# The last batch's self-attention, token tile by token tile, in a post-norm decoder layer

## What was changed

In the last batch the score stream first makes the near scores (first 128 keys) of all heads for the first token tile, a quad of heads with 128 queries each in a tile, and then the near and far scores of the second token tile. The attention stream goes through all heads of the first token tile, then of the second, and transposes and projects a quad of heads of one token tile at a time. `norm1` and `scale1` are split into one of each token tile; those of the first come ahead of the second tile's second transpose. Near tiles of the second token tile are not masked (all of their keys are allowed). As the projection weights are used twice, slices 3 to 7 are kept whole in the low part of the query/key/value weights once the last rotations have read it; slices 0 to 2 stay in the three slots. All eight query pairs have to be held at once: pairs 4, 5 and 7 go to the halves of `q_T` whose queries have been used, pair 6 to `xT_s`. `ORDER` is a new merge of the streams.

```diff
@@ score_ops
+    if b == B - 1:
+        ops = [("near", i) for i in range(QUADS)]
+        for i in range(QUADS):
+            ops += [("near", QUADS + i), ("far", i)]
+        return [(kind, b, i, 0) for kind, i in ops]
@@ mix_ops
-    return [(kind, b, i, 0) for kind, i in ops] + [("norm1", b, 0, 0), ("scale1", b, 0, 0)]
+    ops = [(kind, b, i, 0) for kind, i in ops]
+    close = [[(kind, b, 0, t) for kind in ("norm1", "scale1")] for t in range(TT)]
+    if b < B - 1:
+        return ops + close[0]
+    at = ops.index(("turn", b, QUADS + 1, 0))
+    return ops[:at] + close[0] + ops[at:] + close[1]
@@ ORDER
-    "rrrrrmsmrrrssmmmrsrsmsmmmsmscrmmmsmrmmrmmmmrcmmmmmcrssmsmmcmmmrccmmmmcmmccrrmmcrrcmsmmrmmscmsxrrsxsmsxmmx"
-    "mxsrmmrmmsxmxxmxsmsmxxrmmxsxsmxrrxmmmxmxxmxmmsxxmmxxxxxxrrxxmmxmmxmxrmcmxsmsxsmmsxrmxmsnmrcxmmscxmnxmssxm"
-    "mnrmrnxxmmxmxmnmxrxxssxsxrxmrmxmxxxmrxmmxxxrmxxxxmmmxxsmxnnxxsmomnxmmxxsoonmmsmrmxncrmcmsmcnxsmmmxnrxrmnn"
-    "sxmsrmxmxxmmmxsnmxnxxmxxsmsmxmsxxmommxxmmxxmmxmxxmxxxnoxxmmxxmmxnxoxmmmxmcxyncxyxcxynxynyxxxxnyyyxxxnxyxx"
-    "nyxyyxyxynyoxxyyxyxyyyxyyoxxyxyxyxyxxyyxynxxyxyynxyonnnonnnoooonnnonnnnonn")
+    "rrrrrmsmrrrssmrsmmrsmmsmmmsscrmmmsmrmmrmmmmrmmsmcmsmcsmmmmmrmmmmcmmrccmmmrrccccrrmmmsrcmmscsxrsmrxssmmmxm"
+    "rxmsxmsmmmsrrmsxxmmxmmxsmsrrxxmxmmmmmxxmxmrmxxxmxsxrrxmxmxmmxxxmxmmxmxsxxmsxsrxmmxcrmssxsxmmmrrcxcmmxrnmx"
+    "nssxsmmmmmnmsxmxmxsxmmrmxxnmxxnxxmmrxxmrxxrxxmmmmxmxxxxxsmrxxmxxxnmmrmxmxnsrxcmxmrmrosnmxcmxnoxmmsscmsmmx"
+    "msxmxxmsxmomxxxxsmmxxosmmxmxsxxxmmxxxxxxxmsxxmmmxxxnmmmnxmmmxncxmnxmxnmmxyxcyyycnxxxxnxyyxyxxxxyyxnoyyyyx"
+    "xyxyoonxyyyxnxyyxyyxxyxoyyxnxxyyyxyxnyxnxynxnyxxnynnyonnooonnnnonnnonnnnonno")
@@ queries, kept weights
+        def mix_at(b, i):
+            return (i % PAIRS, i // PAIRS) if b == B - 1 else divmod(i, 2)
+        def queries(b, j):
+            if b < B - 1 or j < 4:
+                return q_T[:, j % 4].rearrange("p h (t q) -> p h t q", t=TT)
+            if j == 6:
+                return xT_s[:].rearrange("p h (t q) -> p h t q", t=TT)
+            first, step = {4: (0, 1), 5: (2, 1), 7: (0, 2)}[j]
+            return q_T[:, first:first + step + 1:step, :, 0:P].rearrange("p t h q -> p h t q")
...
+            def keep_wo(j):
...
+                sp.dma_start(wq_lo[:, :, kept_cols(j)].bitcast(F32),
+                             wo_parts[j].rearrange("p (a n) -> p a n", a=2)).then_inc(wo_kept[kept(j)], 16)
@@ near (TensorE)
+                if b == B - 1:
+                    t, i = divmod(j, QUADS)
+                    wait_for(pe, "rotated", b, 2 * i + 2)
+                    for a in range(2):
+                        ins = mm(ps[:, a * T:(a + 1) * T].rearrange("p (h q) -> p h q", h=2), k_T[:, i // 2, 0:P],
+                                 queries(b, 2 * i + a)[:, :, t, :], start=True, stop=True)
+                    ins.then_inc(filled, 1)
+                    return
@@ mix (TensorE)
-                j, t = divmod(i, 2)
+                j, t = mix_at(b, i)
...
+                n = QUADS * t + j // 2 if b == B - 1 else j
+                if (b, "near", n) in masked_at:
+                    wait_for(pe, "causal", b, masked_at[b, "near", n])
+                else:
+                    wait_for(pe, "expd", b, tile_at[b, "near", n])
@@ projection of the last batch (TensorE)
+            def proj_last(i):
+                b = B - 1
+                t, quad = divmod(i, QUADS)
+                wait_for(pe, "attn_lo", b, i)
+                if i == 0:
+                    wait_for(pe, "ln1", b - 1, 0)
+                elif quad == 0:
+                    wait_for(pe, "ln1", b, 0, t - 1)
+                x_of = [a[:, i % 2].rearrange("p a (h q) -> p (a h) q", h=2) for a in (a_hi, a_lo)]
+                for j in (2 * quad, 2 * quad + 1):
...
+                    for m in range(2):
+                        for p, (x, w) in enumerate(((0, 0), (0, 1), (1, 0))):
+                            ins = mm(acc[:, t, :], x_of[x][:, 2 * (j % 2) + m], w_of[:, w, m, :],
+                                     start=(j == 0 and m == 0 and p == 0),
+                                     stop=(j == PAIRS - 1 and m == 1 and p == 2), skip_group_check=True)
+                ins.then_inc(sig["projected", 0], 1)
@@ norm1 (VectorE)
-            def norm1(b):
-                wait_for(dve, "projected", b, PAIRS - 1)
+            def norm1(b, t):
+                wait_for(dve, "projected", b, QUADS * (t + 1) - 1 if b == B - 1 else PAIRS - 1)
...
-                layer_norm(0, range(TT), do, done, h)
+                layer_norm(0, group(b, t), do, done, h)
@@ causal (GpSimd)
+                if (b, kind, i) not in masked_at:
+                    return
...
+                if kind == "near" and b == B - 1:
+                    p, heads = p_near[:, i % NEAR].rearrange("p a (h q) -> p (a h) q", h=2), 4
```

More of the change, by code:

```diff
@@ L188 @@
        "attn_first": PAIRS, "attn": PAIRS, "attn_T": 2 * PAIRS, "attn_lo": PAIRS, "projected": PAIRS,
-       "ln1": 8, "rstd1": 1, "k_hi": 2, "k_lo": 2, "xv": 1}
-PER_GROUP = {"ln2": 10, "rstd2": 1, "y1_bias": 1, "quant_y": 7, "quant_o": 7, "y_T": 1, "o_T": 1, "query": 2,
+       "k_hi": 2, "k_lo": 2, "xv": 1}
+PER_GROUP = {"ln1": 8, "rstd1": 1, "ln2": 10, "rstd2": 1, "y1_bias": 1, "quant_y": 7, "quant_o": 7, "y_T": 1, "o_T": 1, "query": 2,
              "q_hi": 2, "q_lo": 2, "xmax": 4 * XPAIRS, "n_hi": 2, "n_lo": 2, "xsum": 2 * XPAIRS, "xexp": 2 * XPAIRS,
@@ L291, in build_decoder @@
         mask_hi, mask_lo = x_hi, x_lo
-        ident_r = wq_hi[:, 0, 0:P]
+        ident_r = wq_hi[:, 0, NH * HD:NH * HD + P]
         spare = xp_T[:].rearrange("p j k m q -> p (j k m q)").rearrange("p (s c n) -> p s c n", s=PIECES - PLAIN, c=CK)
@@ L319, in build_decoder @@
         w1_in, w1_hi_done, w1_lo_done = sem("w1_in"), sem("w1_hi_done"), sem("w1_lo_done")
+        wo_kept = [sem(f"wo_kept{i}") for i in range(PIECES)]
         wo_in = [sem(f"wo_in{i}") for i in range(WO_SLOTS)]
@@ L361, in wait_filled, with kept, kept_cols @@
                 eng.wait_ge(filled, where[kind, b, i, t, k] + 1)
-        tiles = [(k, i) for k, _, i, _ in score_ops(0)]
-        tile_at = {t: n for n, t in enumerate(tiles)}
+        tile_at, masked_at = {}, {}
+        for b in range(B):
+            tiles = [(k, i) for k, _, i, _ in score_ops(b)]
+            tile_at |= {(b, *t): n for n, t in enumerate(tiles)}
+            masked = [t for t in tiles if b < B - 1 or t[0] == "far" or t[1] < QUADS]
+            masked_at |= {(b, *t): n for n, t in enumerate(masked)}
+        def mix_at(b, i):
[7 more added lines that the diff above has]
+            return q_T[:, first:first + step + 1:step, :, 0:P].rearrange("p t h q -> p h t q")
+        def kept(j):
+            return PIECES - 1 if j == WO_SLOTS else j - WO_SLOTS - 1
+        def kept_cols(j):
+            return slice(2 * C * kept(j), 2 * C * (kept(j) + 1))
         def released(key):
@@ L372, in released @@
                 "rot": ("roped", 3 * i + 2), "val": ("values", 0),
-                "near": ("capped", tile_at.get(("near", i))), "far": ("capped", tile_at.get(("far", i))),
+                "near": ("capped", tile_at.get((b, "near", i))), "far": ("capped", tile_at.get((b, "far", i))),
                 "mix": (("attn_first", "attn")[(i or 0) % 2], (i or 0) // 2), "turn": ("attn_T", 2 * i + 1), "ctx_k": ("k_lo", 1), "ctx_v": ("xv", 0),
@@ L419, in load_wo @@
                     sp.dma_start(wo_s[:, slot].rearrange("p a m c -> p (a m c)").bitcast(F32), wo_parts[j]).then_inc(wo_in[slot], 16)
+            def keep_wo(j):
+                if kept(j) == PIECES - 1:
+                    wait_filled(sp, "rot", B - 1, 0)
+                    wait_filled(sp, "val", B - 1)
+                else:
+                    wait_filled(sp, "rot", B - 1, 2 * kept(j) + 2)
+                for n in range(PIECES):
+                    sp.wait_ge(piece_lo[n], 2)
+                for slot in range(WO_SLOTS):
+                    sp.wait_ge(wo_out[slot], 16 * len(range(slot, PAIRS, WO_SLOTS)))
+                sp.dma_start(wq_lo[:, :, kept_cols(j)].bitcast(F32),
+                             wo_parts[j].rearrange("p (a n) -> p a n", a=2)).then_inc(wo_kept[kept(j)], 16)
             def store_wo(j):
@@ L502, in _ @@
                     swap_halves(b, i)
+                    if b == B - 1 and i and i % 2 == 0:
+                        keep_wo(WO_SLOTS + i // 2)
+                elif kind == "mix" and b == B - 1 and i == 0:
+                    keep_wo(WO_SLOTS)
                 elif kind == "rot" and i == 2 * PLAIN - 1:
@@ L517, in _ @@
                         load_wo(0, i + WO_FLAT)
-                elif kind == "proj" and PAIRS <= b * PAIRS + i + WO_SLOTS < B * PAIRS:
+                elif kind == "proj" and PAIRS <= b * PAIRS + i + WO_SLOTS < (B - 1) * PAIRS + WO_SLOTS:
                     load_wo(*divmod(b * PAIRS + i + WO_SLOTS, PAIRS))
@@ L613, in far @@
                 wait_for(pe, "rotated", b, 2 * i + 2)
+                if b == B - 1:
```

(101 more changed lines are left out.)

## The computation

```python
qkv = x @ Wqkv                        # xq, xk rotated; 2 key/value heads for 16 query heads
logits = 30 * tanh(xq @ xk.T * SCALE / 30)
scores = softmax(where(causal, logits, -1e30))
x = layernorm(x + (scores @ xv) @ Wo)

q = w8a8_linear(x, wq, bq)            # q = round(x / s), s = max|x| / 127 of each token
k, v = ctx @ wk.T + bk, ctx @ wv.T + bv
o = softmax(q @ k.T / 4 + mask) @ v   # 16 heads of 16
x = layernorm(x + w8a8_linear(o, wo, bo))

mask = top4(softmax(x @ Wr.T + br))   # of 16 blocks
x = layernorm(x + (gelu(x @ W1.T) * mask) @ W2.T)
```

## Where the time went without the edit

| | |
|---|---|
| time, median of 3 runs | 385.34 us (384.92 to 386.81) |
| the profiled execution's own time | 383.44 us |
| its span | 381.7 us |
| TensorE (PE) busy | 359.9 us, 94% |
| VectorE (DVE) busy | 264.2 us, 69% |
| ScalarE (ACT) busy | 212.3 us, 56% |
| GpSimd (POOL) busy | 149.3 us, 39% |
| mean granted TensorE clock | 0.979 |

### Profiler output for the unedited kernel

One profiled execution on the slowest core, in us unless ns is written; L12 is line 12 of the kernel. 1 busy time (PEld: TensorE's weight loads), 2 busy tenths in 40 slices (PEclk: granted clock), 3 DMA queues, 4 the chain that ended last, 5 costly groups with the idle time before them and its releaser, 6 DMA issues. The chain is left out here.

```text
span 381.7 us, 7921 instructions
## 1 busy us (share of the span) xinstructions
PE 359.9 (94%) x2670; PEld 309.2 (81%) x2670; DVE 264.2 (69%) x816; ACT 212.3 (56%) x428; POOL 149.3 (39%) x165
## 2 busy tenths in 40 slices
PE   8999999999999999999999999999999857999894
PEld 7778899769897887898978898988878646898683
DVE  1997886775797878758992687666786876804723
ACT  1478794166649626765777634567993123473240
POOL 4787759664633234632523243243412210100101
PEclk9999999999999999999999999999999976999988
DMA  7964476874434436371443126461240033000000
GB/s 281 359 225 137 140 274 205 227 204 113 126 77 133 140 90 201 96 194 58 111 114 110 37 88 198 102 147 58 79 159 31 4 85 78 17 17 2 2 27 27
DMA packets 30727, 45.56 MB, mean 119 GB/s; under 512 B 3776, under 2 KB 21472, under 8 KB 30688
## 3 DMA queue, kind: packets, MB, share of 16 engines
q1 hardware_dynamic: 24688, 40.08, 34.2%
q10 hardware_dynamic: 6000, 4.98, 5.0%
HBM read 26.31 MB, written 5.24 MB: 83 GB/s over the span
## 5 line engine op out<-in xcount | busy, mean ns | idle before, releaser
L1565 POOL TENSOR_TENSOR a_lo<-a_flat,a_hi 128x512 fp32r<-128x512 f32 x32 | 41.5, 1297 | 27.8 <-ACT a_flat L941 27.8
L1554 POOL TENSOR_TENSOR q_T<-q_T,rope_s 128x512 f32<-128x512 f32 x24 | 30.8, 1289 | 50.5 <-DMA rope_s<-rope_t 50.3
L663 PE MATMUL acc<-wo_s,a_hi 128*128 128x256 f32 x256 | 48.5, 289 | 0.0
L630 PEld LDWEIGHTS bank<-v_s,p_near 128*128 128x128 f32 x256 | 36.4, 191 | 9.8 <-issue 7.6
L630 PE MATMUL bank<-v_s,p_near 128*128 128x129 f32 x256 | 42.5, 277 | 0.8 <-POOL p_near L1572 0.5
L663 PEld LDWEIGHTS acc<-wo_s,a_hi 128*128 128x128 f32 x256 | 39.4, 189 | 2.5 <-POOL a_lo L1565 1.1
L557 PE MATMUL bank<-x_hi,wqkv_hi 128*128 128x256 f32 x124 | 39.2, 316 | 0.0
L996 ACT ACTIVATE a_s<-bank,a_rec 128x128 f32<-128x128 f32 x64 | 19.9, 363 | 29.5 <-DVE a_rec L1237 25.5
L1595 POOL TENSOR_TENSOR small<-small,half 128x1 f32<-128x1 f32 (+1 forms) x17 | 11.0, 648 | 63.8 <-DVE small L1254 63.8
L1369 DVE CUSTOM_DVE_ANT_0 q_int<-bank,mask_s 128x256 bf16<-128x256 f32 x96 | 34.2, 419 | 2.5 <-PE bank L743 2.4
L663 PE MATMUL acc<-wo_s,a_lo 128*128 128x256 f32 x128 | 35.7, 279 | 0.0
(11 more groups left out here) (189 smaller groups left out, 987.5 us busy)
## 6 DMA issues: line engine op xcount, KB each, us to landing
wo_s<-wo_parts SPq DMA_DIRECT2D x24, 512.0 KB, 3.6
rope_s<-rope_t SPq DMA_DIRECT2D x54, 128.0 KB, 2.4
wo_parts<-wo_s SPq DMA_DIRECT2D x8, 512.0 KB, 3.5
xs<-in_wo SPq DMA_DIRECT2D x8, 256.0 KB, 5.2
kS<-xo_T ACTq DMA_DIRECT2D x16, 128.0 KB, 3.0
qS<-xo_T ACTq DMA_DIRECT2D x12, 128.0 KB, 2.8
stage<-in_wqkv SPq DMA_DIRECT2D x2, 512.0 KB, 5.6
xp_T<-in_wqkv SPq DMA_DIRECT2D x2, 512.0 KB, 8.0
```

Of the source, the lines that this page charges most:

```text
L630: ins = mm(o, p_near[:, j % NEAR, m, t * P:(t + 1) * P], v_s[:, 0, j // 4, :], start=True, stop=(t == 0))
L663: ins = mm(acc[:, t, :], a[x], wo_s[:, slot, w, m, :], start=(j == 0 and t == 0 and m == 0 and p == 0), stop=(j == PAIRS - 1 and m == 1 an ...
L1554: g.tensor_tensor(dst, dst, (rope_s if b else rope_t)[:, n % 2], ALU.add).then_inc(sig["rotated", 0], 1)
L1565: g.tensor_tensor(a_lo[:, j % 2], a_flat[:, j % 2], a_hi[:, j % 2].bitcast(F32), ALU.subtract)\
```

## A guess before measuring

TensorE was taken to bound the kernel, busy 359.9 of 381.7 us; 9.1 us idle plus 2.7 us of low clock made 11.8 us, about 7.5 of it gained, less 0.5, gave 7 us: 378.3 us, range 373.5 to 383.0.

## Timing with the edit

The kernel now needs 2.6% less time.

The changed kernel takes 374.25 us (median of 4 runs, 371.32 to 376.42) against 385.13 us before: ratio 0.9735, 95% interval 0.9683 to 0.9786, 10.9 us less. The profiled execution took 375.09 us with a span of 373.4 us; TensorE is busy for 356.7 us of it (96%), and the mean granted clock is 0.991.

A forecast was written before the change was run, and what follows sets the result against it.

The forecast's parts named there:

- Idle time behind the last projection is what can be gained: Behind the last batch's self-attention, 300 to 330 us: TensorE idles 9.1 us in all, nearly all of what it loses.
- Only one tile's normalisation stands between the last projection and the first query: Last batch: first token tile is normalised during the second's last context, transpose and projection work; no separate size given.
- The low clock is 2.7 us of the stake: From 310 to 320 us: 5.89 us busy at clock 0.54 would be about 3.2 at full clock, 2.7 us at stake.
- The third batch's network is the filler: New merge order holds the third batch's feed-forward network back as filler work for TensorE; no separate size given.
- Some 60% of 11.8 us, about 7.5 us, less 0.5 us for split score matmuls: Idle time plus low clock: 11.8 us at stake, some 60% gained; 512-column score matmuls becoming 256-column pairs cost 0.5; net 7.
- Idle time of 2.20 us behind the cross-attention and 5.34 us at the end stays: Behind the last cross-attention and in the closing stretch: this idle time is not helped, since the last network needs both tiles.
- The strongest way to the other side, filler missing where TensorE had no idle time, and late rotations: Filler missing earlier, halved matmuls and late rotations stalling the last attention: some 3 us net, 388 us; slower 0.11.

## Review

### Why the prediction was right, and where it missed

The forecast was 378.3 us, with 373.5 to 383.0 us as its range; measured were 374.25 us, inside the range by less than 1 us. **Main cause:** about 10 us of TensorE's work moved from ahead of the last batch's last projection to behind it, where TensorE had stood idle, and the stretch behind it did not grow. The last projection ends at 292.8 us instead of 301.4 us, and from there to the end (the closing stretch) it takes 80.6 us instead of 80.3 us. In the orders that were tried, neither half of the change gains alone. With the split attention (token tile by token tile) kept and the second batch's network (11.9 us: three quarters of its hidden layer and two output products) put back ahead of the last projection, the kernel took 389.26 us, 15.0 us more. With that network late but attention and normalisation as before, three orders took 388.44, 393.42 and 394.48 us, and the closing stretch 86.8 to 94.5 us.

*Idle time behind the last projection is what can be gained.* Right. From that point to the end TensorE's idle time fell from 17.0 to 10.9 us. The Trainium skill ("Perfetto Trace Analysis", Optimization Strategy) says of stretches with different limits that "performance may be improved by interleaving those regimes in addition to optimizing within each regime". The trace agrees for the two halves together, 8.3 us of span. A run with only the late network shows the other side: taken out of a dense stretch, the same work uncovered waits there (idle time ahead of the last projection 14.5 instead of 4.7 us, though 3.2 us of that stand in the first 100 us, where nothing had been moved).

*Only one tile's normalisation stands between the last projection and the first query.* Right. The time from the last projection to the first matmul of cross-attention's scores fell from 17.0 to 12.0 us. With the late network and one normalisation for both tiles TensorE waited 6.04 us for the first quantised integers, from which the query is made, with the split 0.63 us. With only the first tile's early quantisation undone it waited 3.05 us, and the closing stretch took 2.3 us more; but the stretch ahead came out 2.3 us shorter in that execution, and the total, 377.8 us, was not clear of the changed kernel's. So what the early quantisation alone is worth stays open.

*The low clock is 2.7 us of the stake.* The mechanism held and is rather larger. The granted clock of the closing stretch rose from 0.90 to 0.98 on average. The stretch holds 10.1 us more work but only 6.5 us more busy time, which leaves about 3.6 us for the clock, by estimate. Matmuls of cross-attention's scores had taken 226 ns behind the long idle time, where 0.54 of full clock was granted, and 120 ns later. The Trainium skill ("TensorE: Matmul & The Clock Gate", Part 1) names two clock levels, 1.2 and 2.4 GHz, and idleness as what brings the lower one; the ratio of 226 to 120 ns agrees.

*The third batch's network is the filler.* This step missed. The third batch's hidden layer did move back, but it stood behind the last projection before as well: it went from between the cross-attention scores (320 to 331 us) to behind the last cross-attention (337 to 344 us). What crossed the last projection and fills the wait behind it is the second batch's network. The forecast had read the direction of the merge and not whose network goes where. With the second batch's put back, 19.8 us of the closing stretch were idle; but the third batch's did not stand between the scores there. It did with the split attention in the old order, where 19.8 us of 83.8 us were idle too, but where TensorE waited 4.3 us for the first integers. Whether it would be filler enough in a better order stays open.

*Some 60% of 11.8 us, about 7.5 us, less 0.5 us for split score matmuls.* 60% of 11.8 us is 7.1 us and not 7.5 us, and the share was mis-sized. Between the profiled executions TensorE's idle time fell by 5.0 us (21.8 to 16.7 us) and its busy time by 3.3 us (359.9 to 356.7 us), 8.3 us of span against the forecast 7 us. The medians differ by 10.9 us, since the profiled execution of the kernel before (383.44 us) lies under its median and that of the changed kernel (375.09 us) above. That the measured time lies inside the range is in part luck: the forecast had another filler in mind and a smaller term for the clock. The 0.5 us did not show: a score tile in two halves takes 0.86 us, and between the start of a whole one and of the next matmul the kernel before also has 0.86 us (247.94 to 248.80 us).

*Idle time of 2.20 us behind the cross-attention and 5.34 us at the end stays.* Half right. The end keeps its 5.1 us. Behind the last cross-attention, up to the last network's hidden layer, the idle time fell from 2.4 to 1.0 us: two waits of 0.55 us for the output projection and one of 0.27 us are gone, as the third batch's hidden layer now stands there.

*The strongest way to the other side, filler missing where TensorE had no idle time, and late rotations.* Both are real. The kernels with only the late network had 11.6 to 15.6 us of idle time ahead of the last projection instead of 4.7 us, and lie 3 to 9 us over the one before. The split attention in the old order waited 19.4 us for rotated queries and took 427.06 us. In the changed kernel they cost 1.2 us: idle time ahead of the last projection is 5.9 instead of 4.7 us, with one new stall of 1.85 us and no wait for the last batch's rotations.

What stays open: whether some order with whole-batch normalisation could also gain, since only three were tried.

### What to carry to other kernels

Cut the trace at the last instruction that everything later depends on, and compare length and busy time on both sides. Here the stretch behind it, bound by waits, took 10 us more work without growing, and the dense one ahead of it ended 8.6 us earlier for what it gave away; in a variant where that work had covered waits it ended no earlier (301.6 us). The late work and the shorter chain gained together and neither gained alone in the orders tried, so undo each alone before one of them gets the credit. An order of operations belongs to its kernel: with the old order the split attention took some 42 us more than the kernel before.

### What the runs showed of the hardware

In the kernel before TensorE stood idle for 4.09 us from 300 to 310 us; from 310 to 320 us, with 4.11 us idle, the granted clock was 0.54, and work ran at nearly half speed (226 instead of 120 ns for one matmul). So these gaps cost more than their length: by estimate some 3.6 us on top of the 6.2 us of idle time that the change removed in the closing stretch. In the changed kernel a wait on ScalarE for a 4.27 us transfer of one batch's keys, and the transfers that it then issued (3.0 us), stood ahead of another batch's exponentials, and TensorE stood for 1.85 us until they were there.
